# Small operations of a normalisation, a spectral chain and a pipeline ramp in another order

## The edit

Nothing is computed that was not computed before; the order changes. In the forward pass the matmul that sums the means moves ahead of the first of the last four transforms, the one that sums the squares ahead of the third, and the inverse root goes ahead of the patch of the modes' first entry. In the modes pass `v` 0 is brought back first, energy has its own corner of PSUM, and the order of high and low parts of the four banks follows. In the gradient pass the scales of the second norm come before the evictions of `g`, the scales of the strip (needed by the last step alone) are made two steps into the pipeline, and the first gradient and the first low part go ahead of the `y` and the addition of their round.

```diff
@@ -383,12 +383,13 @@
                 for o in range(HALF, PARTS):
                     if o < PARTS - 1:
                         transposes(CG - 1, o + 1)
-                    if o == PARTS - 2:
+                    if o == HALF:
                         pe.wait_ge(sums_in, 1)
                         nc.tensor.matmul(small[:, 0:GROUPS], ones[:], ag[:, :, 0], start=True, stop=True).then_inc(sums, 1)
+                    if o == HALF + 2:
+                        pe.wait_ge(sums_in, 2)
+                        nc.tensor.matmul(small[:, 0:GROUPS], ones[:], v1[:], start=True, stop=True).then_inc(sums, 1)
                     last_transform(o)
-                pe.wait_ge(sums_in, 2)
-                nc.tensor.matmul(small[:, 0:GROUPS], ones[:], v1[:], start=True, stop=True).then_inc(sums, 1)
 
             @block.scalar
             def _(act):
@@ -418,10 +419,10 @@
                 last.then_inc(z_used, 1)
                 for o in range(HALF, PARTS):
                     turned(CG - 1, o)
+                act.wait_ge(root_in, 1)
+                nc.scalar.activation(root[:], v0[:], ACT.Sqrt).then_inc(root_done, 1)
                 act.wait_ge(modes_done, CG * WPARTS)
                 nc.scalar.activation(xs[:, :, CH:C], x_modes[:, :, CH:C], ACT.Copy).then_inc(xs_second, 1)
-                act.wait_ge(root_in, 1)
-                nc.scalar.activation(root[:], v0[:], ACT.Sqrt).then_inc(root_done, 1)
 
             @block.vector
             def _(dve):
@@ -462,20 +463,18 @@
                 then(V.tensor_tensor(tmp[:], ag[:, :, 0], m0[:], ALU.subtract))
                 then(V.tensor_tensor(tmp[:], tmp[:], tmp[:], ALU.mult))
                 V.tensor_tensor(v1[:], tmp[:], ag[:, :, 1], ALU.add).then_inc(sums_in, 1)
-
+                dve.wait_ge(sums, 2)
+                V.tensor_scalar(v0[:], small[:, 0:GROUPS], EPS_GN, None, ALU.add).then_inc(root_in, 1)
+                dve.wait_ge(root_done, 1)
+                inverse_root(V, then, r0, v0, root, inv, tmp)
+                then(V.tensor_tensor(masked[:], r0[:], t["diag"][:], ALU.mult))
+                then(V.tensor_reduce(t["r0p"][:], masked[:], axis=AX.X, op=ALU.add))
                 dve.wait_ge(modes_done, CG * WPARTS)
                 dve.wait_ge(xs_first, 1)
                 dve.wait_ge(xs_second, 1)
                 V.scalar_tensor_tensor(xs[0:1, 0].rearrange("r (g s) -> r g s", s=GROUP),
                                        m0[0:1, :, None].to_broadcast([1, GROUPS, GROUP]), -float(H * W),
                                        x_modes[0:1, 0].rearrange("r (g s) -> r g s", s=GROUP), ALU.mult, ALU.add)
-                dve.wait_ge(sums, 2)
-                V.tensor_scalar(v0[:], small[:, 0:GROUPS], EPS_GN, None, ALU.add).then_inc(root_in, 1)
-                dve.wait_ge(root_done, 1)
-                inverse_root(V, then, r0, v0, root, inv, tmp)
-                then(V.tensor_tensor(masked[:], r0[:], t["diag"][:], ALU.mult))
-                then(V.tensor_reduce(t["r0p"][:], masked[:], axis=AX.X, op=ALU.add))
-
 
 def modes_pass(nc, sb, ps, sem, x_tiles, tab, t, x_in):
 
@@ -497,12 +496,13 @@
 
         turned = back_ps[0][0]
         small1 = mixed_ps[:, 0, 0].rearrange("p x d -> p (x d)")
+        small2 = mixed_ps[:, MS // 4, 0].rearrange("p x d -> p (x d)")
 
         link = sem("dve_link")
         sums_in, sums = sem("sums_in"), sem("sums")
         energy_in, y_rooted = sem("energy_in"), sem("y_rooted")
         raw_in, tables_hi = sem("raw_in"), sem("tables_hi")
-        banks = [(1, 0), (1, 1), (0, 1), (0, 0)]
+        banks = [(0, 1), (1, 0), (0, 0), (1, 1)]
         BANK = MODES // 2
         everything, low = slice(0, P), slice(RI, P)
         x_turned, diagonal = sem("x_turned"), sem("diagonal")
@@ -563,9 +563,8 @@
                 V.tensor_tensor(ew_lo[:], ew_raw[:], ew_hi[:].bitcast(F32), ALU.subtract)
 
 
-                low_part(0)
                 dve.wait_ge(comb_done, 1)
-                dve.wait_ge(back, 2)
+                dve.wait_ge(back, 1)
                 for half in (1, 0):
                     part = slice(half * BANK, (half + 1) * BANK)
                     V.tensor_tensor(prod[0:RI, part].rearrange("r m c -> r (m c)"), back_ps[0][half][0:RI],
@@ -586,13 +585,15 @@
                 V.tensor_reduce(dc_energy[:], dc_square[:].rearrange("r (g s) -> r g s", s=GROUP), axis=AX.X, op=ALU.add
                                 ).then_inc(sums_in, 1)
 
+                low_part(0)
+                dve.wait_ge(sums, 1)
+                V.tensor_scalar(energy[:], small2[:, 0:GROUPS], ENERGY_MIN, None, ALU.max).then_inc(energy_in, 1)
+                low_part(1)
                 dve.wait_ge(sums, 2)
-                V.tensor_scalar(energy[:], small1[:, 2 * GROUPS:3 * GROUPS], ENERGY_MIN, None, ALU.max).then_inc(energy_in, 1)
                 V.tensor_copy(t["totals"][:], small1[:, 0:2 * GROUPS].rearrange("p (i g) -> p i g", i=2))
-                low_part(1)
-                low_part(2)
                 dve.wait_ge(y_rooted, 1)
                 V.reciprocal(t["y_scale"][:], t["y_root"][:])
+                low_part(2)
                 V.tensor_scalar(t["y_unscale"][:], t["y_root"][:], 1 / (N * EH_LIFT), None, ALU.mult)
                 low_part(3)
 
@@ -619,23 +620,23 @@
                     A.activation(part_of(everything, v, half), back_of(everything, v, half), ACT.Copy).then_inc(hi_done, 1)
 
                 act.wait_ge(back, 1)
-                high_part(0)
-                high_part(1)
-                act.wait_ge(back, 2)
                 for half in range(2):
                     part = slice(half * BANK, (half + 1) * BANK)
 
                     A.activation(prod[RI:P, part].rearrange("r m c -> r (m c)"), back_ps[0][half][RI:P],
                                  ACT.Square).then_inc(squared, 1)
                 act.wait_ge(product_done, 1)
-                high_part(2)
+                high_part(0)
+                act.wait_ge(back, 2)
+                high_part(1)
                 act.wait_ge(product_done, 2)
                 act.wait_ge(dc_read, 1)
+                high_part(2)
                 high_part(3)
                 act.wait_ge(energy_in, 1)
                 A.activation(t["y_root"][:], energy[:], ACT.Sqrt).then_inc(y_rooted, 1)
 
-                act.wait_ge(patch, len(banks))
+                act.wait_ge(patch, 3)
                 act.wait_ge(hi_done, len(banks))
                 for row in (0, RI):
                     A.activation(modes[row:row + 1, :, 0, 0], dc[row:row + 1], ACT.Copy).then_inc(hi_done, 1)
@@ -664,7 +665,7 @@
 
 
                 pe.wait_ge(mixes_done, 2)
-                for v in (1, 0):
+                for v in range(2):
                     for a in range(MA):
                         bank, at = back_ps[v][a // 2], a % 2 * MS * C
                         for twice in range(2):
@@ -674,12 +675,11 @@
                     last.then_inc(back, 1)
 
                 pe.wait_ge(sums_in, 1)
+                T.matmul(small2[:, 0:GROUPS], wy_t[:], sxy[:], start=True, stop=False)
+                pe.wait_ge(sums_in, 2)
+                T.matmul(small2[:, 0:GROUPS], onerow[:], dc_energy[0:1], start=False, stop=True).then_inc(sums, 1)
                 T.matmul(small1[:, 0:GROUPS], ws_t[:], sxy[:], start=True, stop=True)
-                pe.wait_ge(dc_read, 1)
                 T.matmul(small1[:, GROUPS:2 * GROUPS], onerow[:], dc_mean[0:1], start=True, stop=True).then_inc(sums, 1)
-                T.matmul(small1[:, 2 * GROUPS:3 * GROUPS], wy_t[:], sxy[:], start=True, stop=False)
-                pe.wait_ge(sums_in, 2)
-                T.matmul(small1[:, 2 * GROUPS:3 * GROUPS], onerow[:], dc_energy[0:1], start=False, stop=True).then_inc(sums, 1)
 
             @block.gpsimd
             def _(pool):
@@ -750,7 +750,7 @@
 
         x_out = [sem(f"x_out{i}") for i in range(XSLOTS)]
         ghost_ps, ghosts = sem("ghost_ps"), sem("ghosts")
-        v1_in, rooted, link, scales = sem("v1_in"), sem("rooted"), sem("norm_link1"), sem("scales")
+        v1_in, rooted, link, lifted = sem("v1_in"), sem("rooted"), sem("norm_link1"), sem("lifted")
         y_done, x1_done, hi_done, lo_done = sem("y_done"), sem("x1_done"), sem("x1_hi"), sem("x1_lo")
         grad_done, sq_done, sum_done = sem("grad_done"), sem("sq_done"), sem("sum_done")
         mag_done, out_done = sem("mag_done"), sem("out_done")
@@ -944,9 +944,11 @@
                 for g in range(GROUPS):
                     make_g(g)
                 for n in range(len(steps) + LAG_GRAD):
+                    if n == LAG_GRAD:
+                        gradient(steps[0], 0)
                     if n < len(steps):
                         y(steps[n])
-                    if lagged(n, LAG_GRAD):
+                    if n > LAG_GRAD and lagged(n, LAG_GRAD):
                         gradient(lagged(n, LAG_GRAD), 0)
                     if n < len(steps) and steps[n].lane == lanes_of(steps[n].unit) - 1:
                         ghost_columns(steps[n])
@@ -959,7 +961,7 @@
 
```

(45 more changed lines are left out.)

## The program it belongs to

```python
def reference(x, W):                       # x: (8, 512, 512, 32), W: (32, 32, 32, 32)
    # layer 0: group norm, then a spectral convolution of the low 32 x 32 modes
    xf = rfft2(gn(x), axes=(1, 2))
    out_low = einsum("bxyc,xycd->bxyd", xf[:, :32, :32, :], W)
    x = x + irfft2(pad(out_low), s=(512, 512))
    # layer 1: group norm, 3x3 average pool, Sobel in both directions, magnitude
    p = avg_pool3_same(gn(x))
    gx, gy = depthwise3(p, sobel_x), depthwise3(p, sobel_y)
    return x + sqrt(gx * gx + gy * gy + 1e-6)
# gn: 16 groups of 2 channels, mean and variance over the image and the group, eps 1e-5
```

## The kernel as it stood

| what | value |
|---|---|
| time, median of 2 runs | 542.0 us (541.64 to 542.36) |
| the profiled execution: its time / the span shown | 541.19 us / 539.4 us |
| spans of the 8 cores | 535.6 to 539.4 us |
| busy share PE / DVE / ACT / POOL | 87% / 74% / 63% / 38% |
| 112 to 150 us (tail of the forward pass, modes pass): PE busy, granted clock | 23.43 of 38 us, 0.82 |
| 166 to 177 us (ramp of the gradient pipeline) | 3.88 of 11 us, 0.52 |
| 177 to 192 us (ramp, second part) | 14.73 of 15 us, 0.74 |
| 192 to 500 us (the pipeline in full run) | 306.85 of 308 us, 0.92 |

### Its profile

One profiled execution on the slowest core, in us unless ns is written; L12 is line 12 of the kernel. 1 busy time (PEld: TensorE's weight loads), 2 busy tenths in 40 slices (PEclk: granted clock), 3 DMA queues, 4 the chain that ended last, 5 costly groups with the idle time before them and its releaser, 6 DMA issues.

```text
span 539.4 us, 19104 instructions; the slowest of 8 cores (535.6 to 539.4 us)
## 1 busy us (share of the span) xinstructions
PE 469.5 (87%) x8436; PEld 269.3 (50%) x8436; DVE 397.0 (74%) x531; ACT 337.2 (63%) x373; POOL 204.4 (38%) x180
## 2 busy tenths in 40 slices
PE   1676797995483999999999999999999999999982
PEld 0112232375262665555675555675556755555531
DVE  1667888874577477667676768888888878889674
ACT  1001121222271377878777779889999889999794
POOL 2300000000060244444444456555555545555453
PEclk9979899997776688888888889999999999999997
DMA  8999999986737932567666667776877767753334
GB/s 247 332 322 336 338 337 344 328 277 164 237 83 184 312 127 75 146 193 192 189 184 197 187 186 217 235 217 190 272 230 225 222 204 229 214 176 112 93 110 143
DMA packets 27266, 116.01 MB, mean 215 GB/s; under 512 B 6016, under 2 KB 8336, under 8 KB 24368
## 3 DMA queue, kind: packets, MB, share of 16 engines
q1 hardware_dynamic: 26800, 114.13, 68.8%
q0 software_dynamic: 384, 0.67, 0.6%
HBM read 78.47 MB, written 34.21 MB: 209 GB/s over the span
## 4 chain that ended last, share of the span: by engine, by line
PE 63%; DVE 5%; ACT 2%; issue 1%; POOL 0%; DVEq 0%; ACTq 0%; POOLq 0%
PE gps L937 48%; PE yps L915 13%; DVE gt L1046 2%; DVE xb L1014 1%; ACT mps L982 1%; PE yps L891 1%; DVE xb L1040 1%; ACT phi L967 1%; ACT sq L976 1%; POOL ssum L859 0%; PE yps L877 0%; DVE plo L1033 0%; PE gps L877 0%; DVE xb L1022 0%; ACT gh L987 0%
## 5 line engine op out<-in xcount | busy, mean ns | idle before, releaser
L859 POOL TENSOR_TENSOR ssum<-sq 128x512 f32<-128x512 f32 x146 | 187.3, 1285 | 182.9 <-ACT sq L976 180.9
L976 ACT ACTIVATE sq<-gps 128x1024 f32<-128x1024 f32 x146 | 148.7, 1022 | 62.4 <-PE gps L937 60.2
L937 PE MATMUL gps<-phi,hmat 128*32 128x512 f16 (+1 forms) x2592 | 165.2, 380 | 2.5 <-ACT sq L976 2.5
L937 PE MATMUL gps<-plo,hmat 128*32 128x512 f16 (+1 forms) x2592 | 165.3, 379 | 1.2 <-issue 1.2
L1014 DVE SCALAR_TENSOR_TENSOR xb<-yps,y_unscale,xb 128x1024 f32<-128x1024 f32 (+1 forms) x77 | 89.6, 1172 | 70.5 <-PE yps L915 70.5
L937 PEld LDWEIGHTS gps<-plo,hmat 128*32 128x32 f16 x2592 | 73.6, 101 | 66.2 <-issue 2.3
L1033 DVE SCALAR_TENSOR_TENSOR plo<-xb,lift,phi 128x1040 f16<-128x1040 f32 (+1 forms) x80 | 97.3, 1225 | 3.9 <-ACT phi L967 3.9
L441 DVE BATCH_NORM_STATS2 bn<-xb 128x6 f32<-128x512 f32 x120 | 72.6, 678 | 34.1 <-DMA xb<-x_rows 34.1
L937 PEld LDWEIGHTS gps<-phi,hmat 128*32 128x32 f16 x2592 | 71.9, 101 | 50.5 <-ACT sq L976 4.5
L1040 DVE SCALAR_TENSOR_TENSOR xb<-xb,mean,mps 128x1024 f32<-128x1024 f32 (+1 forms) x80 | 92.4, 1163 | 3.3 <-ACT mps L982 3.3
L967 ACT ACTIVATE phi<-xb,lift 128x1040 f16<-128x1040 f32 (+1 forms) x80 | 84.5, 1068 | 8.5 <-DVE xb L1022 8.5
(11 more groups left out here) (130 smaller groups left out, 184.7 us busy)
## 6 DMA issues: line engine op xcount, KB each, us to landing
out_units<-xb SPq DMA_DIRECT2D x288, 113.8 KB
xb<-x_rows SPq DMA_DIRECT2D x15, 2048.0 KB, 20.6
xb<-x_tiles SPq DMA_DIRECT2D x52, 520.0 KB, 5.1
xb<-x_tiles SPq DMA_DIRECT2D x5, 2080.0 KB, 18.1
wt_t<-w_dram SPq DMA_DIRECT2D x2, 2048.0 KB, 27.5
xb<-x_rows SPq DMA_DIRECT2D x4, 512.0 KB, 17.8
gt<-gt SPq DMA_DIRECT2D x8, 128.0 KB, 2.4
gt<-gh SPq DMA_DIRECT2D x8, 128.0 KB, 2.4
```

The costliest lines, as they stand in the source:

```text
L859: nc.gpsimd.tensor_tensor(ssum[:, s.two, half * HALF_COLS:(half + 1) * HALF_COLS], sq[half][:, 0], sq[half][:, 1], ALU.add).then_inc(sum_d ...
L937: last = T.matmul(gps[half][cols, d, subs.start * GROUP * UP:subs.stop * GROUP * UP], hmat[:, v, d, near, cols], src.rearrange("p b c u -> ...
L976: A.activation(sq[half][:], gps[half][:], ACT.Square).then_inc(sq_done, 1)
```

## A guess before measuring

TensorE, busy 306.85 of 308 us from 192 to 500 us, was taken as unchanged, with a serial chain ahead of it setting the end. Gains 0.7 + 2.6 + 3.1 + 1.4 + 1.2 = 9.0 us gave 533.0 us, range 530.3 to 536.8.

## On the chip

Faster: a run takes 4.7% less time than it did.

| | before | changed |
|---|---|---|
| all executions timed together | 10, median 540.86 us (538.48 to 549.16) | 13, median 535.13 us (514.91 to 542.71) |
| ratio of the undisturbed executions | | 0.9532, 95% interval 0.9513 to 0.9552 |
| the profiled execution: its time / the span shown | 541.19 / 539.4 us | 514.91 / 513.1 us |

The change is faster, by 4.7% in the ratio. One thing has to be known to read that number: in some executions the granted clock of a pair of cores (0 and 1, 2 and 3, ...) falls to 0.81 for some 160 us, the ratio takes of the changed kernel only executions without such a fall, and none of the 10 executions of before came near the times of one without a fall; over all executions the median moved by 1.1% only. The clocks of 14 executions of the changed kernel are on record: 5 had no such fall, and in the other 9 at least one pair fell, 13 of 56 pairs in all.

A forecast was written before the change was run, and what follows sets the result against it.

The forecast's parts named there:

- what is saved there should reach the end one for one: Between 114 and 183 us a serial chain of small operations sets the end; time saved there shortens the whole kernel equally.
- its strongest risk: Full run: TensorE, loaded earlier, is granted 0.89 instead of 0.92, costing 10 us; time near 543 us.
- The forward tail: End of the forward pass: transforms and patch come 1.1 us later, but the root chain is done early; gain 0.7 us.
- The modes pass: Sums start 1.8 us sooner, low parts fill waits; the pass ends near 147.0 instead of 149.58 us; gain 2.6 us.
- The norms and the strip's scales: Ramp: norms fit VectorE's 2.25 us idle ahead of g's first eviction, strip scales go where it has slack; gain 3.1 us.
- The gradient ahead of the sixth y: Ramp: the gradient put ahead fills TensorE's 1.46 us wait at 175.35 us; gain 1.4 us.
- The clock in the ramp: TensorE's clock, 0.52 from 166 to 177 us, then 0.74 to 192, rises earlier with shorter pauses; estimated gain 1.2 us.
- the three terms of the gradient pass: Ramp gains: norms and strip scales 3.1 us, gradient ahead of the sixth y 1.4, earlier clock rise 1.2.

## Looking back

### Why the prediction was wrong

The forecast was 533.0 us with a range of 530.3 to 536.8; the changed kernel's executions without a fall of the clock took 515 to 516 us, against 541 us. The median of all 13 executions, 535.1 us, lies inside the range by coincidence: it mixes times near 515 us with times of 533 to 543 us, in which at least one pair of cores had the low clock.

**The main cause: with the forward and modes passes in their new order TensorE's clock falls less often, and a fall costs some 20 us.** In the profiled execution of the kernel before, the granted clock of all cores fell to 0.81 while g was made, near 157 us, and came back near 318 us; TensorE is the bound there and was busy all the time, so it did 2324 matmuls between 192 and 310 us where the changed kernel's did 2699 at a clock of 1.00. From the 12th squares to the end before took 329.4 us and the changed kernel 310.7: of the 27.5 us between the two, 18.7 lie in a stretch where the change moves nothing, and the old order took 310.6 us there in an execution without a fall. Within one execution cores that fell took 529 to 531 us and their neighbours 507 to 517.

What makes the fall rarer was looked for by parts, on one chip. With only the forward and modes parts of the change 3 of 24 pairs of cores fell, and the executions without a fall were as fast as with the whole change (ratio 0.953); with only the gradient part 14 of 16 fell, and the kernel took 540.4 us against 540.8; with only the modes part 6 of 16 fell, four of them in spans of 570 to 579 us. The kernel before had 22 of 28. So the modes part makes the fall rarer, and what the forward part adds was not tested by itself. Counted by executions, 7 of 14 with the new modes pass had no fall on this chip, and none of 11 with the old one; on another chip 18 of 25 against 10 of 42, each of the 25 with a pause added; on a third 0 of 12, again with a pause, against 1 of 11, so there the new order did not help.

**The step that failed** was the first: "what is saved there should reach the end one for one", with the full run of the gradient pipeline, 192 to 500 us, as a constant. Its clock of 0.92 was in the profile before and was taken as given. It was the mean of 0.81 up to about 318 us and of 1.00 after it, under a load that did not change, so it was a state that something sets off, not a property of the load. The prediction even named that clock as its strongest risk, but only downward, as something that more load would press from 0.92 to 0.89.

**The direct gain, that of the shorter chains at equal clock, was mis-sized too**: 9.0 us predicted, 3.6 to 4.9 measured. Cores without a fall ended at a median of 514.8 us in the kernel before (174 cores) and 511.2 in the changed one; cores with one at 536.6 and 532.6; executions without any fallen core had a median of 520.5 us (7 of the kernel before) and 515.65 (5 of the changed one). They did not all run on the same chip, so the size is good to a us or so; on the one chip with executions of both orders without a fall, the new order with a pause of some 3.4 us in it took 518.4 or 519.3 us against 520.3, by which an estimate of the gain is 4.4 to 5.3 us. By term:

- The forward tail, predicted 0.7 us: 1.1 (8.2 to 7.1 us from the statistics to the modes pass).
- The modes pass, predicted 2.6 us: from the start of the back matmuls to g it was 2.5 (13.8 to 11.3 us). Another 1.6 came ahead of them (10.7 to 9.1 us from the first transposes), where the mixing matmuls ran at the upper level of the clock on more cores; two other profiled executions with the old modes pass took 9.9 and 10.3 us there, so most of it is not the change's.
- The norms and the strip's scales, predicted 3.1 us: 2.9 (16.3 to 13.4 us from g to the first addition), as reasoned.
- The gradient ahead of the sixth y, predicted 1.4 us: nothing. With it put back the kernel took 515.2 us, ratio 0.952 against 0.953 with the whole change. The wait of 1.5 us that it fills was real, but TensorE was idle without a named cause for 3.7 us with the late gradient and for 5.2 us with the early one between 160 and 520 us (medians of the cores).
- The clock in the ramp, predicted 1.2 us: not seen as a gain. From the first addition to the 12th squares the changed kernel takes 42.3 us; the old order takes 40.2 when its clock does not fall. Some 2 us of what the norms had saved are given back there, and those unnamed idle stretches come to 1.9 us in that execution of the old order. The traces point to what they are: each one longer than 0.6 us ended 0.8 to 1.6 us after a 16 KB packet of the DMA queue for instructions had landed, so TensorE seems to have waited for its next instructions. Why there is more of it in the new order was not tested.
- Taken together, the three terms of the gradient pass, 5.7 us predicted, did not reach the end: with that pass left in its old order the executions without a fall took 513.5 to 517.7 us, with the whole change 514.9 to 516.4.

**What stays open** is why the clock falls less often in the new order. That g comes sooner does not explain it: with 3.4 us of pause ahead of g in the changed kernel none of 48 pairs fell, and with the pause ahead of the modes pass 7 of 52, where the kernel before had 35 of 116 on that chip. The distance from the loads does not explain it either: with the loads of before issued 4.2 us later 14 of 52 fell. The share differs by chip as well, 22 of 28, 22 of 44 and 35 of 116 pairs for the kernel before, and on the second of these chips the falls seen began between 24 and 97 us, in a part of the forward pass that no kernel changes. So the 4.7% is what lies between executions with a fall and executions without one; at equal clock the change gave about 1%.

### What to carry to other kernels

Before a forecast takes the bound stage as a constant, split its granted clock by windows: a mean of 0.92 that is 0.81 for 160 us and then 1.00 under the same load is a state worth 22 us here, more than all the operations that the change moved, and a small change elsewhere can alter how often it comes. When times come in groups 20 us apart, count cores and pairs of cores over many executions, and compare cores of equal clock, before crediting an edit with the difference.

### What the runs showed of the hardware

- The fall goes by pairs of cores (0 and 1, 2 and 3, 4 and 5, 6 and 7): both start within 0.5 us and last 159 to 163 us in every trace that has one, also over the pause of 6.7 us in the ramp of the kernel before. The clock then returns to 1.00 with TensorE as busy as before. On two of the chips a fallen core of the kernel before ended 22 us later than the others (536.6 against 514.8 us, medians), and on one of these the falls seen began at g; on the third chip, where the falls seen began in the forward pass, it was 9 us (526.8 against 517.5).
- The Trainium skill, page "TensorE: Matmul & The Clock Gate", Part 1, describes a peak-current limiter that takes a whole die to 13/16 of the clock and holds it while the load lasts. The level agrees (13/16 is 0.8125, the rows show 0.81). The rest does not: here single pairs of a die fell, and the fall ended under full load after 160 us. By that rule a die would be held at 0.81 through the whole full run, and all eight cores of the changed kernel's profiled execution ran it at 1.00 from 192 to 500 us; the measurement decides.
- A pair can be held longer: spans of 570 to 582 us with a mean clock of 0.79 to 0.85 on 8 pairs, two of them of the kernel before. No profiled execution has such a pair; from the mean clocks (0.955 without a fall, 0.84 and 0.80 here) an estimate is that the low clock lasted some 350 to 480 us.
- The idle stretches of TensorE that the profile does not explain ("issue") go with its own instructions. The page lists 66 packets and 1.08 MB for the queue q8, kind instruction, which is 16 KB each. In the eleven profiled executions TensorE had 189 unexplained stretches of more than 0.6 us between 160 and 520 us. Each ended 0.8 to 1.6 us after one of these packets had landed, though they come 5 to 6 us apart, and all of them lie at places in TensorE's sequence of instructions that are a multiple of 256 apart, give or take one, often in the middle of a group of matmuls. The longest was 3.6 us, and in the changed kernel most lie between 170 and 187 us, where the DMA engines had just been busy for a share of 1.00 (166 to 177 us). No run changed this queue, so the cause is read from the traces and not tested.
